# A vision tower's second layer: tokens transposed in 64-row tiles into two banks, results in one bank

## The chip, the cores and the metric

The kernel runs on one core of one Trainium2 chip. A time is the device time of one execution in microseconds (us). Each kernel is run several times, and the median counts. A profile is one execution taken by the hardware profiler; its span goes from the first to the last instruction of the program.

The core has a matrix engine (TensorE, PE in the rows; its weight loads stand apart as PEld), three engines that work on 128 partitions (VectorE or DVE, ScalarE or ACT, GpSimd or POOL), and SyncE (SP), which here issues most transfers. TensorE writes to PSUM alone, eight banks of 512 fp32 values per partition; ACT and VectorE read from there into SBUF. The engines run side by side, each through its own list of instructions in order, and wait for one another by counting semaphores.

## The reference, cut to what matters

```python
# x: (8, 64, 64, 64); all in fp32
h = involution(x)                       # a 3x3 filter made per pixel, -> (8, 4096, 64) tokens
h = concat([cls_tok, h], axis=1)        # 4097 tokens
h = h + retention(layernorm(h))         # Q, K rotated by position; causal, decaying with distance
n = layernorm(h)
w = n @ wr + br                         # router: one number per token
sel = the 2047 tokens of each image with the largest w
y = gelu(n @ w1 + b1) @ w2 + b2         # 64 -> 256 -> 64, for the selected tokens
h = h + n + where(token in sel, y * w, 0)
```

(The last line in the reference's own words: the layer returns its input, which is n, plus the weighted y at the selected tokens.) The kernel computes y for all tokens and multiplies by w, or by 0 where a token is not selected.

## The kernel before, in words

Two images (u = 0, 1) are worked on together, a pair, so there are four pairs. The 64 features of the two images lie side by side, and a chunk is 128 tokens of both; a pair has 32 chunks. For each pair come three stages: the involution, 13 strips (13 rounds of transposes, tap matmuls and apply matmuls); the retention, 16 steps of two chunks; and the second layer (`ffn`, "FFN" below), 16 steps of two chunks and one to finish. `walk` (line 384) sets the order for every engine: retention of pair i, involution of pair i+1 with the second layer norm and the router of pair i woven in, then the FFN of pair i (`more` = True). The last pair has no successor: retention, then FFN with `more` = False. So there are four FFN stages, three with `more` and a last one.

Every engine's list is written out by hand; nothing is scheduled by a planner. A wait such as `pe.wait_ge(s_yev, at(j, NQ, n))` holds the engine, and all behind it on that engine, until the semaphore has counted n events of pair j.

A step k of the FFN stage on TensorE (`ffn`, line 1518):

- hidden layer of chunks 2k and 2k+1 (line 1542): four matmuls, each from 64 rows (one image's features) to 128 hidden features, 256 columns. They go by image to the upper and lower 64 rows of the array. An fp32 matmul has two records in the trace, so a step shows eight.
- with `more`, in steps 8 to 15: a fill (`fill`, line 1285) of the next pair. It waits until GpSimd or VectorE has normalised the quarter of the tokens it needs (two fills to a quarter, `s_norm`) and until ACT has read the fill before. It transposes four chunks, 128 tokens by 2 x 64 features each, with four 128-row transposes into bank `pv`. ACT copies the bank to `xT` (`read_fill`, line 692). In the last stage the fills 4 to 7 of the second layer itself go the same way, in steps 3, 4, 6 and 7 (`LATE_FILLS`); its fills 0 to 3 come earlier, in the retention's last steps, into the two banks of `pa`.
- a count (line 1274) for the router's selection, in some steps: VectorE compares, TensorE sums over partitions, VectorE goes on.
- results of step k-1 (lines 1565 and 1574), called y here: the bias, as two bf16 matmuls of 256 columns, then 16 matmuls (32 records) on the hidden values, into bank (k-1) mod 2 of `pa`. They wait for the gelu of step k-1 and for ACT's read of the results two steps before (`s_yev`, count q-1).
- in step 15 the projection of the next pair's first retention step (line 1396).

ACT in step k: a square for the next pair's layer norm in four of the steps (line 683), two gelus (line 734), the read of a fill, the read of results (line 748). VectorE in an FFN stage: the end of the router, the layer norm of the next pair (lines 790, 809, 822), the eight pieces of the result (lines 1077 and 1082; seven here, one in the next retention) and the first rotation of the next pair (line 996). GpSimd: two of the four centrings, the inverse roots (line 494) and the normalisations (line 498).

The same 64-row transposes as in the change are found in the involution (line 1347): eight patches a strip, 64 rows each, by image to the upper and lower half of the array and to two banks.

Of the kernel before, what the change touches and what calls it, by code (L numbers as in the profile page):

```python
# [12 lines left out]
D = W  # L13
# [16 lines left out]
NFILL = CH // 4  # L30
NQ = CH // 2
NH = HID // 128
LQ, CQ = 4, CH // 4
# [97 lines left out]
def vit_tower(nc, x, cls_tok, conv1_w, conv1_b, bn_gamma, bn_beta, bn_mean, bn_var, conv2_w, conv2_b,  # L131
# [5 lines left out]
    with ExitStack() as ctx:  # L137
# [166 lines left out]
        def at(j, per_pair, n):  # L304

            return 1 + max(pair(j) * per_pair + n, 0)
# [303 lines left out]
        def _(act):  # L612
# [79 lines left out]
            def read_fill(j, kind, n, bank):  # L692
# [4 lines left out]
                else:  # L697
                    act.wait_ge(s_hid, at((j[0], j[1] - 1), NQ, 2 * n + 2))
                nc.scalar.activation(xT[:, 4 * n:4 * n + 4, :].rearrange("p c l -> p (c l)"),
                                     bank, ACT.Copy).then_inc(s_xte, 1)  # L700

            def retention(j):
                for k in range(NSLOT + 1):
# [19 lines left out]
            def ffn(j, more):  # L723
                for k in range(NQ + 1):
# [12 lines left out]
                    if more and k >= NQ - NFILL and k < NQ:  # L737
                        read_fill((j[0], j[1] + 1), 0, k - NQ + NFILL, pv[:, :])
                    if not more and k in LATE_FILLS:
                        read_fill(j, 1, LATE_FILLS[k], pv[:, :])  # L740
                    if k >= 1:
                        q = k - 1
                        act.wait_ge(s_y, at(j, NQ, q + 1))

                        act.wait_ge(s_out, at(j, NSTORED, 0))

                        act.wait_ge(s_ss, at(j, NORMS, NORMS))
                        nc.scalar.activation(yraw[:, :, 2 * q:2 * q + 2, :],
                                             pa[:, q % 2, 0:256].rearrange("p (c u d) -> p u c d", c=2, u=2),
                                             ACT.Copy).then_inc(s_yev, 1)  # L750
# [510 lines left out]
        def _(pe):  # L1261
# [23 lines left out]
            def fill(j, kind, n, bank, ahead=0):  # L1285
# [7 lines left out]
                last.then_inc(s_xt, 1)  # L1293

            def class_token(step):
                if step == 0:
# [221 lines left out]
            def ffn(j, more):  # L1518
# [11 lines left out]
                for k in range(NQ + 1):  # L1530
                    if k < NQ:
# [7 lines left out]
                        for h in range(NH):  # L1539
                            for u in range(2):  # L1540
# [4 lines left out]
                                          start=True, stop=True)  # L1545
                        last.then_inc(s_hid, 1)
                    if more and k >= NQ - NFILL and k < NQ:
                        fill(nx, 0, k - NQ + NFILL, pv[:, :])
                    if not more and k in LATE_FILLS:
                        fill(j, 1, LATE_FILLS[k], pv[:, :])  # L1550
                    if k in ASK_STEPS if more else LATE <= k < NQ and asked < NREQ:
                        count(j, asked)
                        asked += 1
                    if k == 1 and more:

                        pe.wait_ge(s_cmp, at(j, NREQ, NEARLY + 1))
                    if k == 1 and not more:
                        pe.wait_ge(s_xte, at(j, 2 * NFILL, NFILL + NFILL // 2))
                    if k >= 1:
                        q = k - 1  # L1560
                        pe.wait_ge(s_gelu, at(j, NH * NQ, NH * (q + 1)))
                        pe.wait_ge(s_yev, at(j, NQ, q - 1))

                        for l in (0, 64):
                            mm(pa[l:l + 64, q % 2, 0:256].rearrange("p (g d) -> p g d", d=D), ones_b[:, l:l + 64],
                               b2_split[:, :].unsqueeze(1).broadcast_to([128, 4, D]), start=True, stop=False)
                        for c in range(2):
# [3 lines left out]
                            for u in range(2):  # L1571
                                for h in range(NH):
                                    for l in (0, 64):
                                        last = mm(pa[l:l + 64, q % 2, 128 * c + 64 * u:128 * c + 64 * u + 64],  # L1574
                                                  hid[:, q % 2, h, u, 128 * c + l:128 * c + l + 64],
                                                  w2t[:, h, :], start=False, stop=(c == 1 and u == 1 and h == NH - 1))
# [60 lines left out]
```

## Time and profile before

| | |
|---|---|
| runs | 631.05, 632.99, 633.77 us; median 632.99 |
| the profiled execution's own time | 631.02 us |
| its span | 629.1 us |
| mean granted TensorE clock | 0.965 of full speed |
| busy: PE, PEld | 541.9 us (86%), 430.4 us (68%) |
| busy: DVE, ACT, POOL | 490.7 (78%), 338.4 (54%), 357.3 us (57%) |
| fills: records of line 1291 | 144 into `banks` (`pv` is one of these), 112 into `pa` |
| results: records of line 1574 | 2048, mean 223 ns |

Busy times are sums over stages that have different limits, and matmuls overlap, so that their mean durations don't add up to time. What a stage is worth is read from its rows in order of time: a row's first number is its start in us from the beginning of the span, the second how long it (or the merged group of xN) took. A row's idle time, in brackets, is that of its own engine just before it, with what released it.

### The profile page before, as it was taken

The numbers are of one execution on the slowest core, as the hardware profiler recorded it, in microseconds if no ns is written. First come the engines' busy times: TensorE is split into PE (matmuls) and PEld (weight loads), VectorE is DVE, ScalarE is ACT, GpSimd is POOL, SyncE is SP. The second block draws the span as 40 slices with busy tenths as digits, with TensorE's granted clock in tenths as the row PEclk, the third lists the DMA queues.
The fourth block names the chain that finished last, engine by engine and source line by source line (L and its number), as shares of the span: only waits on it lengthen the run. The fifth ranks groups of instructions, "written<-read, shape, count | busy, mean of one in ns | idle before, by whom it ended". The sixth has DMA issues, their size and how long they took to land.

```text
span 629.1 us, 21752 instructions
## 1 busy us (share of the span) xinstructions
PE 541.9 (86%) x8872; PEld 430.4 (68%) x8872; DVE 490.7 (78%) x1007; ACT 338.4 (54%) x652; POOL 357.3 (57%) x252
## 2 busy tenths in 40 slices
PE   2983289999889989999889989999889989888675
PEld 1562178876777768876767768866767768776554
DVE  1552778877988978968988978968988978969776
ACT  3752325548568834448558734448568733236444
POOL 0000666678817735778808735688808635897600
PEclk9996579999999999999999999999999999989898
DMA  6425320100143440100144431101152330000006
GB/s 214 159 73 114 53 68 23 49 3 22 65 114 75 113 91 14 59 2 33 57 108 78 124 81 30 42 3 34 64 119 60 69 68 4 2 2 2 3 2 134
DMA packets 77670, 38.18 MB, mean 61 GB/s; under 512 B 69382, under 2 KB 76166, under 8 KB 76294
## 3 DMA queue, kind: packets, MB, share of 16 engines
q1 hardware_dynamic: 77314, 36.02, 21.8%
q8 instruction: 72, 1.18, 0.8%
q10 hardware_dynamic: 260, 0.78, 0.4%
q14 instruction: 24, 0.20, 0.1%
HBM read 20.02 MB, written 16.78 MB: 58 GB/s over the span
## 4 chain that ended last, share of the span: by engine, by line
PE 44%; DVE 23%; issue 15%; POOL 9%; ACT 4%; DMA 3%; SPq 1%; POOLq 0%; DVEq 0%; ACTq 0%
PE pa L1396 5%; PE banks L1542 4%; PE banks L1417 4%; PE pa L1271 4%; PE banks L1407 3%; PE banks L1455 3%; PE pa L1574 3%; PE banks L1447 3%; POOL st L494 3%; DVE qk L1139 3%; DVE taps L839 3%; PE banks L1431 3%; POOL qk L526 2%; PE banks L1377 2%; PE banks L1357 2%
## 5 line engine op out<-in xcount | busy, mean ns | idle before, releaser
L494 POOL TENSOR_TENSOR st<-st,half 128x16 f32<-128x16 f32 x32 | 98.8, 3089 | 17.4 <-DVE st L811 16.7
L525 POOL TENSOR_TENSOR qk<-terms 128x256 f32<-128x256 f32 x64 | 47.8, 746 | 97.6 <-DVE terms L996 88.7
L734 ACT ACTIVATE terms<-banks,b1t 128x512 f32<-128x512 f32 x128 | 80.8, 683 | 34.2 <-PE banks L1542 34.1
L996 DVE TENSOR_TENSOR terms<-pa,trig 128x1024 f32<-128x1024 f32 x61 | 74.5, 1222 | 17.6 <-PE pa L1396 17.6
L689 ACT ACTIVATE V<-pa 128x256 f32<-128x256 f32 x61 | 23.4, 384 | 118.5 <-DVE terms L996 118.5
L489 POOL TENSOR_TENSOR xn<-X,st 128x1024 f32<-128x1024 f32 x20 | 38.0, 1902 | 64.3 <-DVE st L792 64.3
L1542 PE MATMUL banks<-xT,w1t 64*128 64x256 f32 x512 | 73.3, 406 | 1.3 <-issue 1.3
L1574 PE MATMUL pa<-w2t,terms 128*64 128x64 f32 x2048 | 72.7, 223 | 0.0
L1574 PEld LDWEIGHTS pa<-w2t,terms 128*64 128x64 f32 x2048 | 69.6, 139 | 0.1
L1396 PE MATMUL pa<-wproj,xT 64*128 64x192 f32 x488 | 58.4, 358 | 12.0 <-ACT V L689 10.0
L839 DVE TENSOR_TENSOR taps<-banks,cst 126x320 f32<-126x320 f32 (+1 forms) x104 | 45.4, 478 | 18.9 <-PE banks L1357 18.6
L498 POOL TENSOR_TENSOR xn<-xn,st 128x1024 f32<-128x1024 f32 x27 | 52.5, 1948 | 9.8 <-DVE hi L1114 8.9
L1032 DVE TENSOR_TENSOR scores<-banks,cst 128x512 f32<-128x512 f32 x64 | 43.6, 682 | 12.9 <-PE banks L1407 12.9
L1396 PEld LDWEIGHTS pa<-wproj,xT 64*128 64x128 f32 x488 | 40.4, 192 | 17.7 <-issue 14.7
L1542 PEld LDWEIGHTS banks<-xT,w1t 64*128 64x128 f32 x512 | 45.0, 188 | 8.3 <-issue 1.4
L638 ACT ACTIVATE y<-pa,bn 128x160 f32<-128x160 f32 (+1 forms) x96 | 43.8, 573 | 10.7 <-PE pa L1271 10.7
L526 POOL TENSOR_TENSOR qk<-terms 128x256 f32<-128x256 f32 x64 | 47.9, 749 | 0.0
L1417 PE MATMUL banks<-cst,qk 128*128 128x128 f32 x256 | 42.5, 289 | 5.7 <-POOL qk L526 5.3
L1291 PE MATMUL banks<-cst,xn 128*128 128x128 f32 x144 | 24.7, 298 | 23.9 <-DVE xn L830 20.6
L715 ACT ACTIVATE QKT<-banks 128x512 f32<-128x512 f32 x64 | 38.0, 593 | 10.6 <-PE banks L1417 10.2
L1357 PE MATMUL banks<-y,gen_w 64*126 64x128 f32 (+3 forms) x624 | 43.1, 270 | 0.3 <-DVE taps L839 0.3
L1407 PE MATMUL banks<-QKT 64*128 64x128 f32 x512 | 41.6, 280 | 0.0
(179 smaller groups left out, 1183.1 us busy)
## 6 DMA issues: line engine op xcount, KB each, us to landing
X<-h_scratch SPq DMA_DIRECT2D x32, 256.0 KB, 4.8
out_dram<-yraw SPq DMA_DIRECT2D x32, 256.0 KB
h_scratch<-strip SPq DMA_DIRECT2D x48, 160.0 KB, 1.8
sq<-in_x_dram SPq DMA_DIRECT2D x7, 1024.0 KB, 5.3
trig<-in_position_tables_dram SPq DMA_DIRECT2D x2, 1024.0 KB, 6.2
yraw<-in_x_dram SPq DMA_DIRECT2D x1, 1024.0 KB, 8.1
cst<-in_small_constants_dram ACTq DMA_DIRECT2D x1, 759.5 KB
h_scratch<-strip SPq DMA_DIRECT2D x4, 128.0 KB, 1.7
```

Source lines behind the costliest of these rows:

```text
L494: nc.gpsimd.tensor_tensor(st[:, q, 4, :], st[:, q, 3, :], half[:, 0:2 * CQ], ALU.pow).then_inc(s_rstd, 1)
L498: nc.gpsimd.tensor_tensor(quarter(xn, q), quarter(xn, q), each_feature(stat(q, 4)), ALU.mult).then_inc(s_norm, 1)
L526: nc.gpsimd.tensor_tensor(o[:, :, 1, :, :], a[:, :, 1, :, :], b[:, :, 0, :, :], ALU.add).then_inc(s_qk, 1)
L734: nc.scalar.activation(hid[:, k % 2, h, :, :], ps[:, 2 * (k % 2):2 * (k % 2) + 2, 256 * h:256 * h + 256], ACT.Gelu_apprx_tanh, bias=b1t[:, ...
L839: nc.vector.tensor_tensor(taps[0:K, g % 2, u, 0:nh, :].rearrange("p h (b w) -> p h b w", w=WS), ps[0:K, u, 0:nh * W].rearrange("p (h b w) ...
L996: nc.vector.tensor_tensor(terms[:, 2 * ring:2 * ring + 2, :].rearrange("p t (g n) -> p t g n", g=4), src.unsqueeze(1).broadcast_to(shape), ...
L1357: last = mm(dst[:, rh:nh:3, :], gen_w[us, rh, 0:K], y3[us, HS * g + rh:HS * g + nh:3, :], start=True, stop=True)
L1396: last = mm(projected(j, t)[:, 2 * u:2 * u + 2, :, c, :], xT[us, 2 * t + c, :], wproj[us, :, :, :], start=True, stop=True)
L1407: last = mm(ps[:, u, 128 * c:128 * c + 128], QKT[r, t % QRING, c, 1, :], QKT[r, t % QRING, c, 0, :], start=True, stop=True)
L1417: last = nc.tensor.transpose(pt[:, 128 * (2 * c + a):128 * (2 * c + a) + 128], src[:, a, c, :], const("ident"))
L1542: last = mm(ps[:, 2 * (k % 2) + u, 256 * h:256 * h + 256], w1t[us, 128 * h:128 * h + 128], xT[us, 2 * k:2 * k + 2, :].rearrange("p c l -> ...
L1574: last = mm(pa[l:l + 64, q % 2, 128 * c + 64 * u:128 * c + 64 * u + 64], hid[:, q % 2, h, u, 128 * c + l:128 * c + l + 64], w2t[:, h, :], ...
```

## The change

In the FFN stages the fill is replaced by `fill_halves`: each chunk is transposed as two 64-row tiles, 64 tokens each, the lower 64 tokens into bank 0 of `pa` and the upper 64 into bank 1. Four chunks fill columns 0 to 255 of both banks. `read_fill_halves` on ACT reads both banks in one instruction and puts the halves together again in `xT`. Since `pa` now holds the fills, the results y go to `pv`, one bank without a double: the bias of group q waits until ACT has read group q-1, not q-2. The wait for the router's last reads in `pa` (`s_cmp`) moves from the first result to the first fill, and the last stage's wait of the first result for ACT's reads of fills 0 to 3 (`s_xte`) goes. Fills outside the FFN stages stay as they are. The number of instructions in each engine's list stays the same but for the fills' matmuls.

```diff
@@ ScalarE @@
+            def read_fill_halves(j, kind, n):
+                act.wait_ge(s_xt, at(j, 2 * NFILL, NFILL * kind + n + 1))
+                if not kind:
+                    act.wait_ge(s_hid, at((j[0], j[1] - 1), NQ, 2 * n + 2))
+                nc.scalar.activation(xT[:, 4 * n:4 * n + 4, :].rearrange("p c (r l) -> p r c l", r=2),
+                                     pa[:, :, 0:256].rearrange("p r (c l) -> p r c l", c=4), ACT.Copy).then_inc(s_xte, 1)
...
-                        read_fill((j[0], j[1] + 1), 0, k - NQ + NFILL, pv[:, :])
+                        read_fill_halves((j[0], j[1] + 1), 0, k - NQ + NFILL)
                     if not more and k in LATE_FILLS:
-                        read_fill(j, 1, LATE_FILLS[k], pv[:, :])
+                        read_fill_halves(j, 1, LATE_FILLS[k])
...
-                                             pa[:, q % 2, 0:256].rearrange("p (c u d) -> p u c d", c=2, u=2),
+                                             pv[:, 0:256].rearrange("p (c u d) -> p u c d", c=2, u=2),
@@ TensorE @@
+            def fill_halves(j, kind, n):
+
+                pe.wait_ge(s_norm, at(j, NORMS, LQ * kind + n // (NFILL // LQ) + 1))
+                pe.wait_ge(s_xte, at(j, 2 * NFILL, NFILL * kind + n))
+                for c in range(4):
+                    for r in range(2):
+                        rs = slice(64 * r, 64 * r + 64)
+                        last = nc.tensor.transpose(pa[:, r, 64 * c:64 * c + 64],
+                                                   xn[rs, 4 * n + c, :, :].rearrange("p u d -> p (u d)"),
+                                                   const("ident")[rs, rs])
+                last.then_inc(s_xt, 1)
...
+                    if more and k == NQ - NFILL:
+
+                        pe.wait_ge(s_cmp, at(j, NREQ, NEARLY + 1))
                     if more and k >= NQ - NFILL and k < NQ:
-                        fill(nx, 0, k - NQ + NFILL, pv[:, :])
+                        fill_halves(nx, 0, k - NQ + NFILL)
                     if not more and k in LATE_FILLS:
-                        fill(j, 1, LATE_FILLS[k], pv[:, :])
+                        fill_halves(j, 1, LATE_FILLS[k])
...
-                    if k == 1 and more:
-
-                        pe.wait_ge(s_cmp, at(j, NREQ, NEARLY + 1))
-                    if k == 1 and not more:
-                        pe.wait_ge(s_xte, at(j, 2 * NFILL, NFILL + NFILL // 2))
                     if k >= 1:
                         q = k - 1
                         pe.wait_ge(s_gelu, at(j, NH * NQ, NH * (q + 1)))
-                        pe.wait_ge(s_yev, at(j, NQ, q - 1))
+                        pe.wait_ge(s_yev, at(j, NQ, q))
...
-                            mm(pa[l:l + 64, q % 2, 0:256].rearrange("p (g d) -> p g d", d=D), ones_b[:, l:l + 64],
+                            mm(pv[l:l + 64, 0:256].rearrange("p (g d) -> p g d", d=D), ones_b[:, l:l + 64],
...
-                                        last = mm(pa[l:l + 64, q % 2, 128 * c + 64 * u:128 * c + 64 * u + 64],
+                                        last = mm(pv[l:l + 64, 128 * c + 64 * u:128 * c + 64 * u + 64],
```

TensorE's list in a step with a fill, before: hidden layer, four whole transposes into `banks`, bias, results into `pa` (here an fp32 matmul stands once; `const("ident")` is in the tile `cst`, `b_split` is the bias, `terms` the hidden values, and `ffn_read` is the semaphore `s_yev`).

```order
L1542 MATMUL banks<-xT,w1t 128x256 [waits gelu_done,xT_ready]
L1542 MATMUL banks<-xT,w1t 128x256 x3
L1291 MATMUL banks<-cst,xn 128x128 [waits xT_ready,ln_normed]
L1291 MATMUL banks<-cst,xn 128x128 x3
L1565 MATMUL pa<-b_split,ones_b 64x256 [waits ffn_read,gelu_done]
L1565 MATMUL pa<-b_split,ones_b 64x256
L1574 MATMUL pa<-w2t,terms 64x64 x16
```

The same place after the change (its lines are numbered some 20 higher):

```order
L1561 MATMUL banks<-xT,w1t 128x256 [waits gelu_done,xT_ready]
L1561 MATMUL banks<-xT,w1t 128x256 x3
L1309 MATMUL pa<-cst,xn 128x64 [waits xT_ready,ln_normed]
L1309 MATMUL pa<-cst,xn 128x64 x7
L1582 MATMUL banks<-b_split,ones_b 64x256 [waits ffn_read,gelu_done]
L1582 MATMUL banks<-b_split,ones_b 64x256
L1591 MATMUL banks<-w2t,terms 64x64 x16
```

Eight transposes of 64 columns stand where four of 128 did, and the tiles have changed places: fills in `pa`, results in `banks`. The bias waits for the same semaphores by name, but for one more count of `ffn_read`.

The end of TensorE's list, in the last FFN stage, before and after; here two result groups follow each other with no hidden layer between.

```order
L1542 MATMUL banks<-xT,w1t 128x256 x3
L1565 MATMUL pa<-b_split,ones_b 64x256 [waits ffn_read,gelu_done]
L1565 MATMUL pa<-b_split,ones_b 64x256
L1574 MATMUL pa<-w2t,terms 64x64 x16
L1565 MATMUL pa<-b_split,ones_b 64x256 [waits ffn_read,gelu_done]
L1565 MATMUL pa<-b_split,ones_b 64x256
L1574 MATMUL pa<-w2t,terms 64x64 x16
```

After:

```order
L1561 MATMUL banks<-xT,w1t 128x256 x3
L1582 MATMUL banks<-b_split,ones_b 64x256 [waits ffn_read,gelu_done]
L1582 MATMUL banks<-b_split,ones_b 64x256
L1591 MATMUL banks<-w2t,terms 64x64 x16
L1582 MATMUL banks<-b_split,ones_b 64x256 [waits ffn_read,gelu_done]
L1582 MATMUL banks<-b_split,ones_b 64x256
L1591 MATMUL banks<-w2t,terms 64x64 x16
```

The order is the same; the second of the two groups now writes the bank that the first has just written, and its wait asks for ACT's read of the first.

## Rows read from the trace of the kernel before

**Rows 1.** Chain of waits, first FFN stage: start, us, what; the pieces named.

```profile
208.57 0.39 ACT yraw L748
...
209.00 0.69 DVE yraw L1077
...
213.42 3.27 POOL st L494
...
216.77 2.31 POOL xn L498
219.08 6.85 issue
```

**Rows 2.** Timeline: fill 6 in the three stages, and VectorE's first rotation.

```profile
219.13 0.66 PE L1291 MATMUL banks<-cst,xn 128*128 128x128 f32 x4 [1.12 <-POOL xn L498]
...
224.66 1.23 DVE L996 TENSOR_TENSOR terms<-banks,trig 128x1024 f32<-128x1024 f32 x1 [1.65 <-PE banks L1396]
...
359.84 0.66 PE L1291 MATMUL banks<-cst,xn 128*128 128x128 f32 x4 [1.13 <-POOL xn L498]
...
500.79 0.66 PE L1291 MATMUL banks<-cst,xn 128*128 128x128 f32 x4 [0.95 <-POOL xn L498]
```

**Rows 3.** Timeline: TensorE's weight loads in a step without a fill.

```profile
188.21 0.73 PEld L1542 LDWEIGHTS banks<-xT,w1t 64*128 64x128 f32 x8
...
189.27 0.11 PEld L1565 LDWEIGHTS pa<-b_split,ones_b 128*64 128x64 bf16 x2 [0.33 <-issue]
```

**Rows 4.** Timeline: TensorE's weight loads in a step with a fill.

```profile
211.25 0.73 PEld L1542 LDWEIGHTS banks<-xT,w1t 64*128 64x128 f32 x8
...
212.32 0.42 PEld L1291 LDWEIGHTS banks<-cst,xn 128*128 128x128 f32 x4 [0.33 <-issue]
...
212.90 0.11 PEld L1565 LDWEIGHTS pa<-b_split,ones_b 128*64 128x64 bf16 x2 [0.17 <-issue]
```

**Rows 5.** Timeline: 64-row patch transposes of one strip, and the loads behind them.

```profile
164.41 0.32 PEld L1347 LDWEIGHTS banks<-cst,xblk 64*126 64x126 f32 x8
...
164.65 0.74 PEld L1357 LDWEIGHTS banks<-y,gen_w 64*126 64x126 f32 x12
```

**Rows 6.** Groups by line: count, busy us, mean ns, idle before.

```profile
L652 ACT ACTIVATE patch<-banks 126x512 f32<-126x512 f32 (+1 forms) x52 | 31.3, 602 | 3.8 <-PE banks L1347 3.8
...
L699 ACT ACTIVATE xT<-banks 128x512 f32<-128x512 f32 x36 | 21.5, 598 | 10.2 <-PE banks L1291 10.2
```

**Rows 7.** Timeline, first FFN stage: the fourth quarter on VectorE, and ACT behind it.

```profile
207.86 1.22 DVE L822 TENSOR_TENSOR xn<-X,st 128x1024 f32<-128x1024 f32 x1
...
209.12 1.06 ACT L683 ACTIVATE sq<-xn 128x1024 f32<-128x1024 f32 x1 [0.17 <-DVE xn L822]
...
211.70 0.39 ACT L748 ACTIVATE yraw<-pa 128x256 f32<-128x256 f32 x1
```

**Rows 8.** Timeline, last FFN stage: a fill ahead of a count, and the end.

```profile
591.55 0.42 PEld L1291 LDWEIGHTS banks<-cst,xn 128*128 128x128 f32 x4 [0.33 <-issue]
...
592.37 0.17 DVE L1149 TENSOR_SCALAR banks<-banks 128x6 f32<-128x6 f32 x1 [0.90 <-PE banks L1279]
...
621.66 0.38 ACT L748 ACTIVATE yraw<-pa 128x256 f32<-128x256 f32 x1
621.82 0.30 PE L1565 MATMUL pa<-b_split,ones_b 128*64 128x256 bf16 x2 [0.20 <-ACT terms L734]
```

**Rows 9.** Busy us by stretch: PE, PEld, DVE, ACT, POOL, then granted clock.

```profile
558.00:560.00 2.00, 0.53 (x19) 0.39 (x14) 1.02 (x3) 0.80 (x2) 2.00 (x3) 1.00 0.00 0
560.00:562.00 2.00, 1.55 (x12) 1.30 (x12) 0.00 (x0) 0.60 (x1) 2.00 (x2) 0.72 0.00 0
562.00:564.00 2.00, 2.00 (x36) 1.66 (x36) 0.82 (x2) 1.06 (x1) 2.00 (x2) 0.50 0.04 8
564.00:566.00 2.00, 2.00 (x30) 1.76 (x26) 1.27 (x3) 0.81 (x2) 2.00 (x2) 0.92 0.00 0
...
598.00:600.00 2.00, 0.62 (x21) 0.55 (x18) 1.60 (x5) 0.00 (x0) 0.00 (x0) 1.00 0.00 0
```

## The prediction

> **What bounds the kernel now.** I read the chain of waits first, then the timeline of one second-layer stage on all engines, then the granted clock by stretch. There are four such stages: three with the next pair's work laid into them, and a last one.
>
> The chain [rows 1] runs through TensorE until about 206 us, but the link that then ends last is another one: VectorE's work on the results, then a GpSimd root of 3.27 us and a GpSimd normalisation that ends at 219.08. Only then does it come back to TensorE. So in this stage TensorE is the pace setter up to the sixth fill, and at the seventh (fill 6, which needs the fourth quarter normalised) it stands still for 1.12 us [rows 2]. The same happens in the two stages after it, 1.13 and 0.95 us. Behind fill 6 all is TensorE again: VectorE's first rotation of the next pair waits 1.65 us for a projection that stands behind fill 7 in TensorE's queue [rows 2]. The reader should see two parts: what TensorE saves ahead of fill 6 lengthens that wait, what it saves behind it ends the stage earlier.
>
> **The change part by part.**
>
> *A fill.* From the first hidden-layer weight load to the bias load, a step without a fill takes 189.27 - 188.21 = 1.06 us [rows 3], one with a fill 212.90 - 211.25 = 1.65 us [rows 4]. A fill costs 0.59 us: four weight loads in 0.42, and 0.17 more, since the loader idles 0.33 us ahead of the 128-row loads and 0.17 behind them, against 0.33 us once without a fill. The change issues eight 64-row transposes instead of four 128-row ones. The kernel has these elsewhere: the patch transposes, eight to a strip; their loads start at 164.41 and the next line's at 164.65 [rows 5], so eight take 0.24 us. They follow and are followed by other 64-row work and show no idle. In the fill step the hidden layer ahead is 64-row, the bias behind is not. If one pause is left, as in a step without a fill, the fill costs 0.24 and saves 0.35 us; if both stay, it costs 0.41 and saves 0.18. Below nothing it comes only if the eight loads need more than 0.42, and rows 5 speak against that.
>
> The Trainium skill, "TensorEngine Tiling (Array Packing)", section Key Properties, says that changing the tiling mode drains TensorE. By that rule hidden layer and fill share a mode, one of two drains goes, and 0.35 is right; without it 0.18. Rows 3 to 5 agree with it, and I take 0.35.
>
> *ACT's read of a fill* now takes two banks and writes in runs of 64. Nearest row: the patch read, also 512 wide and reordered, 602 ns, against 598 for today's [rows 6]. I take no change; 0.1 us per fill would hide behind TensorE's step.
>
> *The fills that count.* Eight fills in each of three stages. The first six come ahead of fill 6, and that fill's time is not TensorE's to move: it follows from VectorE, which centres the fourth quarter at 207.86 [rows 7] and goes on without leave from TensorE, and from GpSimd behind it. So these savings go into the wait. How much longer does it get? At most 6 x 0.35 = 2.1 us. But ACT cannot begin the square at 209.12 before VectorE's centring, and its result read of that step stands behind it, at 211.70 to 212.09 [rows 7]. With one bank for results, the next bias, at 212.90 before [rows 4], may come no earlier than about 212.1, so TensorE is at most 0.8 us ahead there; fill 5 adds 0.35. The wait grows from 1.1 to about 2.3 us and costs nothing by itself. Behind its release fill 6 saves 0.18 (the pause ahead of it is in the wait), fill 7 0.35: 0.53 per stage (0.36 to 0.70), 1.6 us in three.
>
> *The last stage* has four of the fills. Its chain goes through VectorE's counting loop. One fill, at 591.55, stands ahead of a count for which VectorE idles 0.90 us [rows 8]: 0.35 saved (0 to 0.6). The other three have TensorE waiting for VectorE ahead of or behind them: nothing.
>
> *Results in one bank.* Each result group now waits until ACT has read the one just before. Normally the hidden-layer matmuls (1.06 us) lie between, and ACT's read takes 0.39, so cover is there; in the three stages the projection covers the last group too. What is queued behind a held bias on TensorE is its result group, the next hidden layer, and so ACT's gelus. Cover is missing once: at the very end the last two groups stand back to back. The read ends at 621.66 + 0.38 = 622.04, the last bias started at 621.82 [rows 8]: with some 0.05 us of signal +0.28 us (0.2 to 0.4), straight on the path to the last store. Without any cover, 0.45 us at 64 groups would be 29 us; the rows leave no place for that.
>
> *The moved waits* cost nothing: the count matmul that TensorE issues just ahead waits for the same signal of VectorE, and in the last stage the gelu that the first result needs comes after the reads that the dropped wait asked for.
>
> *The sum* against the profiled execution, 631.02 us (span 629.1 and 1.9 around it): -1.6 - 0.35 + 0.28 = -1.7 us, 629.3. Then the clock. A longer stand can cost TensorE its full clock. After 558 to 560 us with 0.53 us of matmuls, and a gap on into the next stretch, the granted clock read 0.72, 0.50 and 0.92 in stretches of 2 us [rows 9]: 1.2 GHz instead of 2.4 for part of that time. That loses 2 x (0.28 + 0.50 + 0.08) = 1.7 us of full-clock work, and behind fill 6 everything is TensorE's, so it would be paid in full. But 598 to 600 us, with 0.62 us of matmuls, cost nothing [rows 9], and neither did the stands of 1.1 us. For 2.3 us I put it at one in two per stage: none to three times 1.7, one or two likeliest, +1.7 to +3.4. The sum then is 631.0 to 632.7 for an execution like the profiled one. That one is 2.0 us under the median of the runs shown (632.99), which I read as what differs from run to run. The forecast, no change, thus spans 631 to 635; I place it at 632.8.
>
> **Rivals.**
>
> *The whole saving shows.* The chain names ACT's result read at 208.57 as what released VectorE at 209.00 [rows 1]. If VectorE's chain does follow TensorE, all eight fills count: 3 x 8 x 0.35 = 8.4, less 0.3 at the end plus 0.35, 8.4 us: 624.6 for the median. Against it: the result that VectorE multiplies there was read many steps earlier, and VectorE was still centring until 209.08 [rows 7], so its own queue held it.
>
> *The clock goes (slower).* Place: fill 6, in each of three stages. With a drop in all three, 3 x 1.7 - 1.7 = +3.5 us: 636.5. If the low clock reaches into the next pair's first steps and lasts twice as long, +8.7: 641.7. It decides from the third drop on, or from the second if they last. For it: rows 9; against: the stand is only 2.3 us, and dense work follows, which brought the clock back within those stretches. The Trainium skill, "TensorE: Matmul & The Clock Gate", in its section on why this matters, likewise tells to avoid idle gaps between bursts of matmuls; rows 9 agree in kind.
>
> *The fills get no shorter.* If eight half transposes take what four whole ones do, 0.42 us, only the +0.28 at the end is left: 633.3. Rows 5 are against it, though there the work around is 64-row on both sides.
>
> **How the numbers follow.** The forecast (savings swallowed at fill 6, clock lost up to twice) 0.68, no shorter fills 0.08, the whole saving 0.09, the clock in all stages or for longer 0.15. A change of 0.5% (3.2 us), about what a measurement of this kernel can tell from none, lies at 629.8 and 636.2. Of the forecast I leave 0.02 below 629.8 (no drop, and a run like the fastest) and 0.01 above. Faster 0.11, same 0.74, slower 0.15 (the clock rival's smaller price lies just at the edge, 0.01 of it inside). The forecast's own range is 630.0 to 636.0; the one for 8 in 10 is hardly wider, since it only takes in the nearer end of the slower rival: 629.6 to 636.8.
>
> **What would show it.** From the hidden layer's first load to the bias load in an unheld fill step: about 1.30 us (1.47 would mean that both pauses stay, 1.65 no gain). TensorE's idle time ahead of fill 6: about 2.3 us in each stage, with GpSimd's normalisation as its releaser and ending as long after VectorE's centring as before, some 11 us. Step lengths without a fill: unchanged at 2.2 us, no result group held except the last, by 0.3 us. The granted clock behind fill 6: full or half, and in a profile where it is half, hidden layers of about 2 us there. The prediction is wrong if fill 6 itself moves up by 1 us or more relative to the stage's start, or if result groups stand waiting for ACT's read in many steps.

## The result, and the profile after

| | median, us | range | runs |
|---|---|---|---|
| before, run beside it | 631.59 | 629.86 to 635.01 | 20 |
| changed | 634.27 | 631.13 to 637.00 | 20 |

The ratio is 1.0035, with a 95% interval of 1.0019 to 1.0052: the changed kernel is slower by 1.2 to 3.3 us. The prediction was 632.8, "no change". Its profiled execution took 636.91 us (span 635.1), near the top of its range, so three more were profiled later (below).

**What came as predicted.** TensorE's weight loads in a fill step, answering [rows 4]:

```profile
200.65 0.73 PEld L1561 LDWEIGHTS banks<-xT,w1t 64*128 64x128 f32 x8
201.40 0.48 PEld L1309 LDWEIGHTS pa<-cst,xn 64*128 64x128 f32 x8
201.95 0.11 PEld L1582 LDWEIGHTS banks<-b_split,ones_b 128*64 128x64 bf16 x2
```

From hidden layer to bias 201.95 - 200.65 = 1.30 us, 0.35 less than 1.65. Most of that is the loader's pause ahead of the fill, 0.33 us before and 0.02 now; the pause behind it falls from 0.17 to 0.07. The eight loads take 0.48 us, no less than the four did (0.42). Ahead of fill 6 the saving goes into the stand there, as TensorE's idle time just before fill 6 is called from here on. Fill 6 and VectorE's first rotation in the three stages, answering [rows 2]:

```profile
219.77 0.46 PE L1309 MATMUL pa<-cst,xn 64*128 64x64 f32 x8 [2.01 <-POOL xn L498]
...
224.76 1.23 DVE L1003 TENSOR_TENSOR terms<-banks,trig 128x1024 f32<-128x1024 f32 x1 [1.11 <-PE banks L1415]
...
361.41 0.58 PE L1309 MATMUL pa<-cst,xn 64*128 64x64 f32 x8 [2.01 <-POOL xn L498]
...
367.91 1.22 DVE L1003 TENSOR_TENSOR terms<-banks,trig 128x1024 f32<-128x1024 f32 x1 [1.98 <-PE banks L1415]
...
503.34 0.47 PE L1309 MATMUL pa<-cst,xn 64*128 64x64 f32 x8 [2.01 <-POOL xn L498]
...
509.92 1.22 DVE L1003 TENSOR_TENSOR terms<-banks,trig 128x1024 f32<-128x1024 f32 x1 [2.70 <-PE banks L1415]
```

The stand is 2.01 us each time. In the first stage the rotation waits 1.11 us for TensorE instead of 1.65, the 0.53 us of the sum. In the other two it waits longer. What lies between fill 6 and the rotation in the second stage, TensorE's matmuls and the stretches with the granted clock (the first number behind the five engines' busy times):

```profile
362.13 1.92 PE L1591 MATMUL banks<-w2t,terms 128*64 128x64 f32 x32
363.98 1.63 PE L1561 MATMUL banks<-xT,w1t 64*128 64x256 f32 x8
```

```profile
360.00:362.00 2.00, 0.59 (x10) 0.47 (x12) 1.97 (x2) 0.71 (x2) 1.35 (x1) 0.90 1.05 242
362.00:364.00 2.00, 2.00 (x36) 1.88 (x36) 1.92 (x3) 0.60 (x1) 0.00 (x0) 0.50 0.77 172
364.00:366.00 2.00, 2.00 (x24) 1.66 (x24) 1.38 (x2) 0.72 (x2) 0.00 (x0) 0.74 1.00 222
```

After the stand (0.59 us of matmuls between 360 and 362) the clock is at 1.2 GHz: results take 1.92 us (1.10 at full clock), the hidden layer 1.63 (1.13). This is a fall of the clock, as the prediction described it. The third stage fell too, the first did not.

**What had not been seen.** At the start of the second stage VectorE waits for the next pair's token loads (`X<-h_scratch`). Before, and then after, with a count of TensorE that depends on it:

```profile
329.64 1.22 DVE L790 TENSOR_REDUCE st<-X 128x16 f32<-128x1024 f32 x1 [0.29 <-DMA X<-h_scratch]
...
332.04 1.22 DVE L790 TENSOR_REDUCE st<-X 128x16 f32<-128x1024 f32 x1 [0.97 <-DMA X<-h_scratch]
```

```profile
330.77 1.22 DVE L797 TENSOR_REDUCE st<-X 128x16 f32<-128x1024 f32 x1 [0.92 <-DMA X<-h_scratch]
...
333.84 1.22 DVE L797 TENSOR_REDUCE st<-X 128x16 f32<-128x1024 f32 x1 [1.65 <-DMA X<-h_scratch]
...
336.60 0.20 PE L1286 MATMUL banks<-part,ones_b 128*64 128x6 bf16 x2 [1.58 <-DVE part L1149]
```

The waits add up to 2.57 us instead of 1.26. VectorE's layer norm of the next pair, and behind it fill 6, comes 1.1 us later for it in this profile and 1.1 to 1.4 us later in the four.

**The tail.** TensorE's last bias and VectorE's last result piece, answering [rows 8]:

```profile
627.80 0.30 PE L1582 MATMUL banks<-b_split,ones_b 128*64 128x256 bf16 x2 [0.58 <-ACT yraw L755]
...
629.49 0.69 DVE L1084 TENSOR_TENSOR yraw<-yraw,wsel 128x512 f32<-128x512 f32 x1 [1.86 <-ACT yraw L755]
```

The last bias now waits for ACT's read of the group before, 0.58 us instead of 0.20 for a gelu; the last piece waits 1.86 instead of 1.50. The tail costs 0.36 us.

**The account.** Start of the same VectorE instruction in the changed kernel's profile minus that in the first profile of before, as it grows over each part (us; * marks a fall behind fill 6):

| part (before's times) | predicted | after | again 1 | again 2 | again 3 |
|---|---|---|---|---|---|
| up to the first stage's layer norm (195) | 0 | +0.64 | -0.59 | -0.77 | -0.27 |
| first stage to its rotation (224.7) | -0.53, with a fall +1.2 | -0.53 | +1.01* | -0.53 | +1.00* |
| on to the second stage's layer norm (334.9) | 0 | +1.48 | +1.52 | +1.26 | +1.25 |
| second stage to its rotation (365.4) | as the first | +0.96* | +1.02* | +0.98* | +1.03* |
| on to the third (475.8) | 0 | +0.01 | -0.01 | 0.00 | +0.01 |
| third stage to its rotation (506.3) | as the first | +1.04* | -0.53 | -0.55 | -0.54 |
| last stage up to the selection (610) | -0.35 | +2.01 | +1.09 | +2.82 | -0.11 |
| end | +0.28 | +0.36 | +0.36 | +0.36 | +0.36 |
| sum | | +5.97 | +3.87 | +3.57 | +2.73 |

A stage without a fall gains 0.53 to 0.55; one with a fall loses 0.96 to 1.04, so a fall costs about 1.55 us. Of the 1.25 to 1.52 us up to the second stage's layer norm, 1.1 to 1.4 come at the token loads, the rest in the retention ahead of them. The last stage differs most from profile to profile. What it loses goes roughly with how long it ran at 1.2 GHz (from 506 to 612 us in before's times): 6.8 us in both profiles of the kernel before, 10.2 to 17.1 us in these four.

### The profile page after: what moved, and what is told of

The parts are those of the page before. It is cut to its first block, busy times and chain, and to the rows that moved or that the text cites. A ratio compares the mean times of both kernels' runs of the same rounds, so it can differ in the third digit from the quotient of the medians.

```text
span 635.1 us, 21972 instructions
## 1 busy us (share of the span) xinstructions
PE 538.9 (85%) x8984; PEld 433.5 (68%) x8984; DVE 492.6 (78%) x1007; ACT 336.9 (53%) x652; POOL 357.3 (56%) x252
## 4 chain that ended last, share of the span: by engine, by line
PE 38%; DVE 26%; issue 17%; POOL 11%; DMA 4%; ACT 3%; SPq 1%; DVEq 0%; POOLq 0%; ACTq 0%
PE pa L1415 5%; PE banks L1436 4%; POOL st L494 4%; PE pa L1278 4%; PE banks L1474 3%; PE banks L1426 3%; DVE st L816 3%; DVE taps L846 3%; PE banks L1466 3%; PE banks L1561 3%; DVE qk L1146 3%; PE banks L1450 3%; POOL qk L525 2%; PE banks L1376 2%; POOL qk L526 2%
## 5 line engine op out<-in xcount | busy, mean ns | idle before, releaser
L1561 PE MATMUL banks<-xT,w1t 64*128 64x256 f32 x512 | 76.6, 421 | 1.8 <-issue 1.8
L1591 PE MATMUL banks<-w2t,terms 128*64 128x64 f32 x2048 | 75.0, 227 | 0.0
L1591 PEld LDWEIGHTS banks<-w2t,terms 128*64 128x64 f32 x2048 | 72.2, 143 | 0.0
L1561 PEld LDWEIGHTS banks<-xT,w1t 64*128 64x128 f32 x512 | 46.8, 196 | 9.4 <-issue 1.9
L1474 PE MATMUL banks<-V,scores 128*64 128x64 f32 x1024 | 41.2, 223 | 0.0
```

The lines of the kernel that those rows point to most:

```text
L1474: last = mm(retained[hs, u, c, :], RT[:, t % 2, u, c, hs], V[:, t % VRING, c, 64 * u:64 * u + 64], start=False, stop=(c == 1))
L1561: last = mm(ps[:, 2 * (k % 2) + u, 256 * h:256 * h + 256], w1t[us, 128 * h:128 * h + 128], xT[us, 2 * k:2 * k + 2, :].rearrange("p c l -> ...
L1591: last = mm(pv[l:l + 64, 128 * c + 64 * u:128 * c + 64 * u + 64], hid[:, q % 2, h, u, 128 * c + l:128 * c + l + 64], w2t[:, h, :], start=F ...
```

## Experiments

The theory (C): TensorE's longer stand at fill 6 costs it the full clock. The rival (B): results wait for ACT's read, since they have one bank. Later came the questions whether the last stage has a part and where the late token loads come from. Each kernel was timed beside the kernel before (medians of 631.7, 632.5, 631.6 and 632.4 us in the four sets).

**The results in one bank, fills whole.** From the kernel before:

```diff
-                        fill(nx, 0, k - NQ + NFILL, pv[:, :])
+                        fill(nx, 0, k - NQ + NFILL, pa[:, k % 2, :])
-                            mm(pa[l:l + 64, q % 2, 0:256]
+                            mm(pv[l:l + 64, 0:256]
```

> The move of the results to one bank alone: fills are whole 128-row transposes as before, but into pa by turns, and results go to the single bank. Theory C (the loss is granted clock, lost because TensorE stands longer at fill 6 and works less in the last stage): fills cost 0.59 us again, the wait at fill 6 is 1.0 to 1.2 us, no half clock behind it, only the last result group is held, by 0.3 us: 0 to +0.6 us against before. Theory B (results that must wait for ACT's read cost the time): the loss of the changed kernel, +2 to +3 us, is all here.

630.93 us, ratio 0.9996 (0.9974 to 1.0018); stands of 1.00 to 1.01 us at fill 6, no fall. The bank costs nothing that can be measured, though the tail's +0.36 us stands in its profile too. B falls.

**Matmuls put into the stand.** From the changed kernel, in step 14 of the three stages:

```diff
+                        for _ in range(9):
+                            mm(pt[:, 320:448], w1t[:, 0:128], const("ident"), start=True, stop=True)
                         fill_halves(nx, 0, k - NQ + NFILL)
```

> The changed kernel with nine extra matmuls (128 columns, results never read) ahead of fill 6 in each of the three stages, so that TensorE works where it would wait. They add work, some 1.9 us per stage. Theory C: the idle time ahead of fill 6 falls from 2.0 us to under 0.4, no half clock behind it in these three stages, fill 6 at its old time; 1 to 2.5 us faster than the changed kernel, so within 1 us of before (the last stage's loss stays). Theory B: same as the changed kernel or slower.

631.34 us, ratio 0.9989 (0.9971 to 1.0007). Fill 6 in its first stage:

```profile
219.03 0.46 PE L1309 MATMUL pa<-cst,xn 64*128 64x64 f32 x8
```

No stand and no fall in any stage: adding work takes 2.9 us off the changed kernel's median. (The late token loads go with it; see the fewer matmuls below.)

**Less work, longer stand.** From the kernel before; fills 1 to 5 transpose one chunk of four, so 15 of the next pair's 32 chunks are missing from its result:

```diff
-                for c in range(4):
+                for c in range(1 if short and 1 <= n <= 5 else 4):
```

> The kernel before, with three of the four chunks left out of fills 1 to 5 in the three stages (those tokens are then not transposed): TensorE has some 1.6 us less to do per stage, all ahead of fill 6, results in two banks, last stage as before. Theory C: the wait at fill 6 grows from 1.1 to 2.0 to 2.5 us, half clock follows it in about half of the stages, and the kernel with less work is no faster: 0 to +2.5 us against before. Theory B: no loss, since nothing of the change is in it: -0.5 to +0.3 us.

633.76 us, ratio 1.002 (0.9999 to 1.0040), with a fall in the second stage (its fill 6 and rotation):

```profile
360.22 0.66 PE L1291 MATMUL banks<-cst,xn 128*128 128x128 f32 x4 [2.16 <-POOL xn L498]
...
367.29 1.22 DVE L996 TENSOR_TENSOR terms<-banks,trig 128x1024 f32<-128x1024 f32 x1 [2.84 <-PE banks L1396]
```

Taking work away did not make the kernel faster, and whole fills with two result banks fall as well once the stand is 2.16 us. The interval just reaches 1, so by time alone this is weak.

**Results ahead of fill 6.** From the changed kernel, the results that stand in step 14 (those of step 13) before its fill, on TensorE and ACT:

```diff
-                    if more and k >= NQ - NFILL and k < NQ:
+                    if more and k >= NQ - NFILL and k < NQ and k != NQ - 2:
                         fill_halves(nx, 0, k - NQ + NFILL)
 ...
                         last.then_inc(s_y, 1)
+                    if more and k == NQ - 2:
+                        fill_halves(nx, 0, k - NQ + NFILL)
```

> The changed kernel with the results of step 13 ahead of fill 6 instead of behind it, on TensorE and on ACT, in the three stages: 1.2 us of needed work moves into the wait. Theory C: the wait at fill 6 falls from 2.0 to about 0.8 us, no half clock behind it, and the stage ends 1.2 us earlier besides: 3.5 to 6 us faster than the changed kernel, 1 to 4 us faster than before. Theory B: the group still waits for ACT's read; at most 1 us faster than the changed kernel.

627.76 us, ratio 0.994 (0.9915 to 0.9965). Second stage:

```profile
357.48 0.46 PE L1311 MATMUL pa<-cst,xn 64*128 64x64 f32 x8 [0.85 <-POOL xn L498]
...
361.27 1.22 DVE L1005 TENSOR_TENSOR terms<-banks,trig 128x1024 f32<-128x1024 f32 x1
```

The results fill 1.2 us of the stand; what is left costs no clock, and the rotation no longer waits for TensorE at all.

**The last stage's fills whole.** From the changed kernel:

```diff
-                        fill_halves(j, 1, LATE_FILLS[k])
+                        fill(j, 1, LATE_FILLS[k], pa[:, LATE_FILLS[k] % 2, :])
```

> The changed kernel, but the four fills of the last stage are transposed whole again (four of 128 rows each, into the two banks of pa by turns); the three stages with more work laid in keep the halves. Where does the loss sit? If it sits in the last stage (lighter fills ahead of the counts, and half clock there), the time goes back to about 631.5 us. If it sits in the three stages (longer stand at fill 6, then half clock), nothing changes beyond 0.3 us: 634, and half clock still follows the stand at fill 6 of about 2.0 us in one or two of three stages. The theory that both share it: about 633.

634.45 us (7 runs), ratio 1.0047 (1.0028 to 1.0066): no faster than the changed kernel. By time, halves in the last stage neither cost nor save anything that shows; the loss sits in the three stages. From the first experiment this kernel differs by the halves in the three stages alone, and the two ratios, 1.0047 and 0.9996, lie 3.2 us apart. In its own profile the counting loop lost 3.2 us, with 17.1 us at half clock, though the fills there are whole, so that loop's clock varies from run to run.

**The order alone.** The edit of the fourth experiment, made to the kernel before.

> The kernel before, whole fills and two result banks, but in the three stages step 14's results stand ahead of fill 6 on TensorE, and their read ahead of the fill's read on ScalarE. It tells whether the half transposes have a part in the gain of the same order in the changed kernel (627.8). If the order alone makes the gain, the 1.2 us of results fill the stand of 1.0 to 1.1 us: no wait at fill 6, each stage ends about 1.0 us earlier, 3 us in all, 628.5. If the halves are needed, TensorE is now late at fill 6 instead of waiting (results by 1.2 us against a stand of 1.1), and the whole fills 6 and 7 cost their 0.5 us per stage more than the halves do: 629.5 to 630.5, above the 627.8 by 1.6 or more. With the clock alone counting and no stand left, no half clock behind fill 6 in any stage.

628.15 us, ratio 0.9943 (0.9922 to 0.9963). Second stage:

```profile
358.38 0.65 PE L1293 MATMUL banks<-cst,xn 128*128 128x128 f32 x4
```

No stand, no fall, and VectorE's rotation waits some 0.5 us for TensorE instead of 1.65. Nearly all of the gain needs no half transposes: by time their 0.35 us per fill is worth little even here. In the profiles a stage gains 1.7 us with them (results ahead of fill 6 in the changed kernel) and 1.1 us without. What they gain, 0.6 us a stage, is lost again in that kernel's profile: 0.7 us at the token loads, 0.36 in the tail, and 1.2 in the last stage, which ran at half clock for 17.1 us against 6.8.

**Combined.** Results first, the last stage's fills whole, the very last result group in a bank of `pa`:

```diff
-                        pe.wait_ge(s_yev, at(j, NQ, q))
+                        pe.wait_ge(s_yev, at(j, NQ, q if more or q < NQ - 1 else q - 1))
+                        yb = pv if more or q < NQ - 1 else pa[:, 0, :]
```

> The changed kernel with three edits: step 14's results ahead of fill 6 in the three stages, the last stage's fills whole, and the very last result group in a bank of pa, so that it need not wait for the read of the group before. Against the order edit alone (627.8): the end gives back 0.28 us if the wait for the read was what set it there (the last bias then waits for ScalarE's gelu, 0.2 us, not for the result's read, 0.58 us), and the whole fills in the last stage give back whatever clock they hold there (0 to 2 us) less 0.35 for the longer fill. Expected 627.0 with a range of 626 to 628. If the last stage's lighter fills had no part, 627.5.

627.38 us, ratio 0.9935 (0.9912 to 0.9959). The end:

```profile
617.28 0.30 PE L1585 MATMUL pa<-b_split,ones_b 128*64 128x256 bf16 x2 [0.21 <-ACT terms L741]
...
618.98 0.69 DVE L1086 TENSOR_TENSOR yraw<-yraw,wsel 128x512 f32<-128x512 f32 x1 [1.50 <-ACT yraw L755]
```

The last bias waits for a gelu again and the tail's 0.36 us are back. The median gives 0.4 of the 0.8 us expected, within its noise.

**Matmuls ahead of the counts.** The combined kernel, and in the last stage three unread matmuls before each count:

```diff
+                            for _ in range(3):
+                                mm(pa[:, int(k == 6), 256:384], w1t[:, 0:128], const("ident"), start=True, stop=True)
                         count(j, asked)
```

> As the combined version, and in the last stage three 128-column matmuls whose result nobody reads stand ahead of each count in TensorE's list, where it otherwise stands idle for 0.6 to 1.45 us. They take about 0.25 us each at full clock. If the granted clock in the counting loop is set by how little TensorE does there, the stretches at half clock (3 to 10 us in the last stage) go, hidden layers stay at 1.1 us instead of 2.1, and each low stretch gives back about 1 us of the counting chain: 1 to 3 us less than the combined version, 625 to 626.5. If the clock there doesn't follow TensorE's work, the fillers only delay some counts: the same or up to 1.5 us more.

629.94 us, ratio 0.9962 (0.9942 to 0.9983): 2.6 us slower than the combined version. A miss. Its profile has the clock at 1.00 over the whole counting loop, but so had the profile of the combined version. The three matmuls take 0.94 us, and where VectorE had its numbers ready the count came late:

```profile
581.86 0.94 PE L1578 MATMUL pa<-cst,w1t 128*128 128x128 f32 x6
582.72 0.20 PE L1288 MATMUL banks<-part,ones_b 128*64 128x14 bf16 x2
```

The count does not wait for VectorE but for the matmuls. Whether the loop's clock follows TensorE's work is left open.

**Fewer matmuls in the stand.** As the second experiment, with `range(4)`.

> The changed kernel with four instead of nine 128-column matmuls whose result nobody reads ahead of fill 6 in the three stages. They take about 1.0 us, so TensorE's stand there is cut from 2.0 to about 1.0 us, as in the kernel before. If the length of the stand decides whether the clock falls, and a stand of 1.0 us is short enough, as it was before the change, there is no half clock behind fill 6 in any stage and the time is that of the nine-matmul version, 631.3. If any stand at all does it, or if it was not the stand but the filler's work as such that helped in the nine-matmul version, one or two of three stages still fall to half clock and the time lies between, 632.5 to 633.

631.16 us, ratio 0.9982 (0.9961 to 1.0003). Second stage:

```profile
358.64 0.46 PE L1309 MATMUL pa<-cst,xn 64*128 64x64 f32 x8 [0.93 <-POOL xn L498]
```

A stand of 0.93 us costs no fall in any of the three stages. Both kernels with matmuls in the stand also lack the late token loads (VectorE waits at most 0.25 us in the second stage), so their 2.9 to 3.1 us hold both losses.

**The changed kernel again, three profiles.**

> The changed kernel unaltered, profiled again, the first of three. What is counted is how many of the three stages show half clock behind fill 6. The theory that the three stages carry the loss of 2.2 to 2.7 us, at about 1.5 us for each fall and with 1.2 us saved elsewhere, needs two falls or more in a run on average; with one or none in each profile, the loss must come from another place.

> The changed kernel unaltered, the second of three profiles; expected as for the first: two falls or more in three stages on average if the stages carry the loss, one or none if they don't.

> The changed kernel unaltered, the third of three profiles; expected as for the first: two falls or more in three stages on average if the stages carry the loss, one or none if they don't.

634.90, 634.51 and 633.78 us; two, one and two falls. A fall in the first stage of the third:

```profile
218.86 0.46 PE L1309 MATMUL pa<-cst,xn 64*128 64x64 f32 x8 [2.01 <-POOL xn L498]
...
219.47 1.92 PE L1591 MATMUL banks<-w2t,terms 128*64 128x64 f32 x32
```

With the first profile 7 falls in 12 stages, 1.75 per run: 2.7 us, less the savings of 1.6 and with the tail 1.5 us. That lies inside the measured 1.2 to 3.3 us, so by time alone the falls could do; but the late token loads stand in all four profiles as well.

**Where the instructions stand.** The page counts TensorE's instructions, after and before:

```profile
PE 538.9 (85%) x8984; PEld 433.5 (68%) x8984; DVE 492.6 (78%) x1007; ACT 336.9 (53%) x652; POOL 357.3 (56%) x252
```

```profile
PE 541.9 (86%) x8872; PEld 430.4 (68%) x8872; DVE 490.7 (78%) x1007; ACT 338.4 (54%) x652; POOL 357.3 (57%) x252
```

The halves add 112 matmul records and as many weight loads, and move all behind them. Four unread matmuls at the very start of TensorE's list move them again. In the changed kernel, the combined one and the one before:

```diff
+            for _ in range(4):
+                mm(pt[:, 0:128], const("ident"), const("ident"), start=True, stop=True)
             pe.wait_ge(s_setup, 5)
```

> The changed kernel with four 128-column matmuls whose result nobody reads at the very start of TensorE's work, where it waits for the setup. Nothing in the stages is altered; the instructions behind just stand further on in TensorE's stream. If the late token loads of the second stage follow that position, VectorE waits for them 1.3 us or less, as before the change, instead of 2.6 to 2.9, and the time falls by about 1.2 us to 633. If not, the wait stays at 2.6 or more and the time at 634.3. The falls to half clock behind fill 6 stay in one or two of three stages either way.

> The combined version (results first, last stage's fills whole, last result group in a bank of pa) with the same four matmuls at the start. In its profile VectorE waited 2.3 us for the second stage's token loads. If the position of the instructions is the cause, the wait is 1.3 us or less and the time 0.7 us lower, 626.7; if not, 627.4.

> The kernel before with the same four matmuls at the start. If the position of the instructions sets when the token loads land, the wait at one of the three stages may change by a us either way; the time moves by up to 1 us. If not: 1.3 us at the second stage and the time of the kernel before.

Second stage of the changed kernel with them:

```profile
331.75 1.21 DVE L797 TENSOR_REDUCE st<-X 128x16 f32<-128x1024 f32 x1
...
333.40 1.22 DVE L797 TENSOR_REDUCE st<-X 128x16 f32<-128x1024 f32 x1 [0.23 <-DMA X<-h_scratch]
```

The wait is 0.23 us instead of 2.57, and in the combined kernel 0.14 instead of 2.29. From the first rotation to the second stage's layer norm the shift against before is 0.0 us, where the four profiles without them have +1.25 to +1.5, and the combined kernel +0.8. So in both kernels the loads come in time when the instructions in the stages only stand elsewhere; each is seen in one profile. The times do not show it: 634.7 (ratio 1.0035, 1.0013 to 1.0057), 627.34 (0.9928, 0.9904 to 0.9953) and, for the kernel before, 635.56 (1.005, 1.0026 to 1.0075). The last is slower by 3 us though its stages and loads are as before. Its profile, of one of its fastest runs (632.51 us), has lost 1.4 us ahead of 195 us, and so has the first's; the combined kernel's has lost nothing there. The added matmuls may have a price of their own, which stays unexplained, and by time this set is inconclusive.

How the position acts is seen in part. Transfers around the last strips' stores, ahead of the token loads (queue lines with packets, megabytes and share; then issues with size and median us to landing), in the changed kernel and with the added matmuls:

```profile
q8 instruction: 1, 0.02, 4.2%
issues: line engine op xcount, KB each, median us to landing
h_scratch<-strip SPq DMA_DIRECT2D x1, 160.0 KB, 3.1
h_scratch<-strip SPq DMA_DIRECT2D x1, 128.0 KB, 3.2
```

```profile
q1 hardware_dynamic: 77, 0.10, 9.3%
issues: line engine op xcount, KB each, median us to landing
h_scratch<-strip SPq DMA_DIRECT2D x1, 160.0 KB, 1.8
h_scratch<-strip SPq DMA_DIRECT2D x1, 128.0 KB, 1.7
```

Beside a packet of instructions the stores land after 3.1 to 3.2 us, without one after 1.7 to 1.8, and the loads wait for the last store. The kernel before has such a packet there too. What the changed kernel has besides is a packet that falls earlier among the loads. VectorE's two waits end with the second and the fourth of the eight loads, and its layer norm begins behind them. In the second stage, counted in us from the issue of the first load:

| profiles | packet among the loads starts | fourth load lands | last two stores take | layer norm later by |
|---|---|---|---|---|
| kernel before, two | 6.0, 6.3 | 6.7 | 2.7 to 2.9 | 0.0 |
| changed kernel, four | 4.6 to 4.9 | 7.7 to 8.0 | 3.1 to 3.3 | 1.1 to 1.4 |
| changed and combined, matmuls added | 5.9, 6.0 | 6.7, 6.8 | 1.7 to 1.9 | 0.0 |

All 18 profiles agree, in each of the three stages: where a packet starts 3.1 to 4.9 us after the first issue, the fourth load lands after 7.4 to 8.0 us (24 stages), and where none does, after 6.6 to 7.0 (30 stages). In the second stage the layer norm is late, by 0.7 us or more, where the stores and the fourth load are late together. That is so in the eight profiles with halves in the three stages and no matmuls added in or ahead of them; in the other ten it is late by 0.05 us at most. That the packets move with the place of the instructions is seen where matmuls were added; no run moved a packet and nothing else.

**The kernel before, again.**

> The kernel before unaltered, profiled again. Expected as in its first profile: no half clock behind fill 6 in any of the three stages, a stand of 1.0 to 1.1 us there, and VectorE's wait for the second stage's token loads at 1.3 us.

631.37 us, stands of 1.13 us in all three stages, no fall, 1.1 us of waiting for loads, and no part off the first profile by more than 0.3 us.

## Why the prediction was wrong

- *A fill saves 0.35 us:* right, 1.30 us per step, but its parts lie elsewhere. Put at 0.24 us, the eight loads take 0.48, for they hold a pause themselves: they start in pairs, 0.06 us apart and once 0.21. The Trainium skill, "TensorEngine Tiling (Array Packing)", section Key Properties, says that a change of tiling mode drains TensorE; the trace agrees ahead of the fill, where both sides are 64-row work now and the loader's pause falls from 0.33 to 0.02 us.
- *The savings ahead of fill 6 go into the stand, 0.53 per stage behind it stay:* right, 2.01 us (2.3 predicted) and 0.53 to 0.55.
- *The last stage saves 0.35:* not seen. Whole fills there were no slower, and the counting loop's clock, for which the sum had no term, moves that stage by more (-0.11 to +2.82 us).
- *The tail +0.28:* 0.36.
- *The clock, one in two per stage at 1.7 us each:* right in kind and nearly in size. Over all profiles, stands of 0 to 1.13 us were followed by a fall in none of 33 stages, stands of 2.0 to 2.2 us in 11 of 21, at 1.55 us each. The Trainium skill, "TensorE: Matmul & The Clock Gate", section on why this matters for kernels, tells to avoid idle gaps between bursts; these counts agree in kind. The gap that its advice lets pass is longer than the stands of 2.0 to 2.2 us here, of which half were followed by a fall, and the measurement decides.
- *Fill 6's time is "not TensorE's to move":* this is the step that failed. The sum took that time as VectorE's alone and had no term for what 112 more matmuls in TensorE's list do to VectorE's token loads. At the second stage VectorE started its layer norm 1.25 to 1.5 us later in each of four profiles, 1.1 to 1.4 of it at these loads.

With measured sizes the sum is -1.6 (fills) + 0.36 (tail) + 1.57 x 1.55 = 2.4 (falls, 11 in 21 of three stages) + 1.4 (loads) = +2.6 us, within the measured 1.2 to 3.3. The predicted terms alone, at measured sizes, give +1.2, and the median would have been near 632.8, the forecast. That the forecast's own number fits so well is in part luck: it rested on a median of before of 632.99 from three runs, and twenty give 631.59.

That the sum fits is in part luck too, for it leaves out the last stage, where the four profiles lost 1.45 us on average against the first profile of before. With it the sum is 4.0 us, as much as the four lie above that profile (635.0 us on average against 631.02). But they lie 0.8 us above the changed kernel's median, and that profile 0.6 below the other's. How much of the last stage's loss belongs to the change is open: kernels with halves there lost 1.3 us on average (eight profiles, -1.3 to +2.8), kernels with whole fills and nothing added there 0.5 us (nine, -1.0 to +3.2).

The rival "the clock goes in all stages" was wrong: no profile of the changed kernel had three falls. What the loads cost is read from profiles; no timed run took the late loads away without adding something else.

## What to carry to other kernels

An engine that waits at the end of a stage gains nothing from work taken out ahead of the wait, and it may lose its clock there: put work that must be done anyway into the wait first (here the order alone gave 0.6%, and the shorter work added almost nothing). When a change alters the number of instructions, compare the transfers of later stages too, since all that stands behind has moved. One profile is not enough where a loss comes in one stage of two: count it over several.

## What the runs showed of the hardware

- A partly filled stand costs as little as a short one: with matmuls in it, 0.93 us were left and no clock was lost.
- The same code lost its clock in one run and not in the next: the second stage fell in all four profiles of the changed kernel, the first in two, the third in one.
- Four matmuls at the start of a program with 8984 matmul records changed by more than 2 us how long VectorE waited for a transfer 300 us later.
- A packet of instructions (16 KB) beside the kernel's own transfers goes with slower ones: the fourth token load landed after 7.4 to 8.0 us instead of 6.6 to 7.0, the last stores after 2.7 to 3.7 us instead of 1.7 to 1.9.
